# Gated sum of expert outputs: x beside them, two blocks loaded during the walk, TensorE sums two tiles of seven

**Trace summary.** How to read it: one execution, slowest core, us unless ns; L and a number is a source line. 1 busy time by engine, 2 the same in 40 slices (tenths; PEclk the granted TensorE clock), 3 DMA queues, 4 the chain that set the end, 5 groups by cost and what they waited for, 6 DMA issues and landing times. The chain is left out here.

```text
span 3932.3 us, 106711 instructions
## 1 busy us (share of the span) xinstructions
PE 3355.5 (85%) x26264; PEld 2475.4 (63%) x26265; DVE 3287.6 (84%) x8768; ACT 2575.0 (65%) x6779; POOL 2500.4 (64%) x2631
## 2 busy tenths in 40 slices
PE   7998999999999999999999983588888888887622
PEld 3446888888788888788888863455555555555422
DVE  8787999999999999999999988676766666666448
ACT  4547888888788888788888866455555555554311
POOL 0007777777777777677777732377777777777760
PEclk9998999999999999999999995599999999999755
DMA  6648888888888888888888856211111111111148
GB/s 208 227 164 248 253 255 261 257 254 257 248 260 254 260 259 257 245 251 255 258 259 256 258 182 228 63 28 33 31 31 33 33 29 33 33 28 32 23 72 336
DMA packets 369514, 683.50 MB, mean 174 GB/s; under 512 B 70326, under 2 KB 243202, under 8 KB 368898
## 3 DMA queue, kind: packets, MB, share of 16 engines
q0 software_dynamic: 157888, 427.05, 39.5%
q1 hardware_dynamic: 178566, 217.28, 16.3%
q10 hardware_dynamic: 32444, 32.10, 2.7%
HBM read 588.41 MB, written 87.78 MB: 172 GB/s over the span
## 5 line engine op out<-in xcount | busy, mean ns | idle before, releaser
L762 POOL DMA_INDIRECT KV<-kv_d,src_i x1564 | 1478.7, 945 | 816.5 <-issue 468.5
L1425 POOL DMA_INDIRECT re_src<-src_tab_d,rsrc x1024 | 985.3, 962 | 312.3 <-issue 245.2
L1026 PE MATMUL agg_ps<-msg,oh 128*128 128x264 f32 x3512 | 890.8, 397 | 1.8 <-DVE agg_ps L844 1.8
L1026 PEld LDWEIGHTS agg_ps<-msg,oh 128*128 128x128 f32 x3512 | 633.3, 190 | 86.8 <-ACT oh L935 2.0
L979 PE MATMUL Q<-q,ohT 128*128 128x256 bf16 x5328 | 662.1, 274 | 1.6
L921 ACT ACTIVATE square<-iota_b,off 128x128 bf16<-128x128 bf16 x1784 | 569.2, 392 | 0.3
L861 DVE TENSOR_REDUCE lg<-prod 128x32 f32<-128x1024 f32 x443 | 540.4, 1220 | 15.3
L849 DVE TENSOR_TENSOR msg<-KV,weigh_ps 128x1056 f32<-128x1056 f32 x439 | 542.5, 1236 | 8.1 <-issue 6.9
L857 DVE TENSOR_TENSOR prod<-KV,Q 128x1024 f32<-128x1024 f32 x443 | 532.7, 1203 | 18.0 <-POOLq L753 9.1
L979 PEld LDWEIGHTS Q<-q,ohT 128*128 128x128 bf16 x5328 | 492.7, 98 | 62.8 <-issue 0.4
L1654 PE MATMUL ex_y_ps<-ex_w,ex_hid 128*112 128x256 f32 x1792 | 441.2, 390 | 0.0
(11 more groups left out here) (289 smaller groups left out, 5578.7 us busy)
## 6 DMA issues: line engine op xcount, KB each, us to landing
q<-q_d SPq DMA_DIRECT2D x446, 192.0 KB
y_d<-ex_y ACTq DMA_DIRECT2D x56, 448.0 KB
KV<-kv_d,src_i POOLq DMA_INDIRECT x1564
rg_ye<-y_d SPq DMA_DIRECT2D x5, 3584.0 KB, 24.4
re_src<-src_tab_d,rsrc POOLq DMA_INDIRECT x1024
nu_xs<-xs_d SPq DMA_DIRECT2D x6, 2688.0 KB, 12.1
kv_d<-pr_kv SPq DMA_DIRECT2D x49, 260.0 KB, 2.2
xs_d<-pr_xs SPq DMA_DIRECT2D x49, 256.0 KB, 2.3
```

What stands on the lines that cost most here:

```text
L762: pool.indirect_dma_start(out=KV[:, t % (KVR * G), :], out_offset=None, in_=k.kv_d, in_offset=bass.IndirectOffsetOnAxis(ap=k.src_i[:, t:t ...
L1026: m = pe.matmul(agg_ps[:, 0:HEADS * HW], oh32[ring(s, 2)][:, t, :], msg[ring(s, 2)][:, t, :, :].rearrange("p h e -> p (h e)"), start=False ...
L1425: pool.indirect_dma_start(out=gs[:, t % (RING * RG), :], out_offset=None, in_=k.src_tab_d, in_offset=bass.IndirectOffsetOnAxis(ap=k.rsrc[: ...
```

**Timings so far.**

| | us |
|---|---|
| median of 3 runs | 3935.41 |
| the profiled execution's own time | 3934.06 |
| its span | 3932.3 |
| PE, DVE, ACT, POOL busy | 3355.5, 3287.6, 2575.0, 2500.4 |
| GpSimd's gathers `re_src` (1024) | 985.3 busy, 312.3 idle before them |
| last gather issued | 3815.20 |
| VectorE has the gates | 3848.06 |
| VectorE's first gated sum begins | 3848.23 |
| VectorE's last gated sum ends | 3925.07 |

**Computes.**

```python
alpha = ee / (denom[dst] + 1e-16)          # over 131072 edges
agg = segment_sum(h[src] * alpha[:, :, None], dst, M) + b_gat
scores = _layernorm(agg, ...).reshape(M, HEADS, NUM_EXPERTS).mean(1)
topk_s, topk_i = top_k(scores, 2)
w = softmax(topk_s)
out = 0
for ei in range(4):
    g = where(topk_i == ei, w, 0).sum(-1)
    hh = gelu(x @ W1[ei] + b1[ei], approximate=False)
    out = out + g[..., None] * (hh @ W2[ei] + b2[ei])
x = x + out
```

**Patch.**

`y_d` gets a fifth column of 256 values for x, and `x2_d` goes. Block 0 is loaded in five parts of 896 KB, one in each pass of the walk from block 1's on, and the experts of block 1 in four parts in the last block's pass, all issued by ACT. Block 2 is loaded whole, into the room of the expert weights. Later blocks load into slots as those come free; the last block loads, adds and stores in two parts (4 tiles, 3 tiles). `PT` = 2 tiles of each block, instead of one, are summed by TensorE, so VectorE does five.

```diff
-                sp.wait_ge(ok["h"], NB * UPB * FT)
-                for stores in stored:
-                    sp.wait_ge(stores, 16 * (UPB // 2))
-                sp.dma_start(k.ye0, k.y_d[0:CN, :, :]...).then_inc(k.first_in, 16)
-                sp.dma_start(k.o0, k.x2_d[0:CN, :]...).then_inc(k.first_in, 16)
+                sp.wait_ge(ok["evacuated"], NB * UPB * YT)
+                sp.dma_start(k.slot2, k.y_d[2 * CN:3 * CN, :, :]...).then_inc(k.third_in, 16)
...
+                def early(u, step):
+                    if u is None or isinstance(u.block, int) and u.block != NB - 1:
+                        return
+                    if not isinstance(u.block, int):
+                        if step == 9:
+                            e = u.block - 1
+                            for n in stored:
+                                act.wait_ge(n, 16 * (UPB // 2))
+                            act.dma_start(k.xT[:, bass.ds(e, 1), :, :]..., k.y_d[0:CN, bass.ds(e, 1), :]...).then_inc(k.first_in, 16)
+                    elif step % 5 == 3 and step // 5 < NE:
+                        e = step // 5
+                        act.wait_ge(stored[e % 2], 16 * UPB)
+                        act.dma_start(k.spare[:, :, e, :], k.y_d[CN:2 * CN, e, :]...).then_inc(k.second_in, 16)
...
-                for i in range(1, SLOTS):
-                    load(i)
-                for i in range(SLOTS, NB):
-                    sp.wait_ge(stored[i % SLOTS], (i // SLOTS) * 16)
-                    load(i)
+                pair(1)
+                sp.dma_start(slot3[:, :, :, :], rows(3 * CN, 4 * CN)).then_inc(y_in[3], 16)
+                sp.wait_ge(stored[0], 16)
+                sp.dma_start(k.slot0, rows(4 * CN, 5 * CN)).then_inc(k.first_in, 16)
+                sp.wait_ge(stored[1], 16)
+                pair(5)
+                for part, (a, b) in enumerate(((0, SPLIT), (SPLIT, CW))):
+                    sp.wait_ge(stored[2 + part], 16)
+                    sp.dma_start(k.slot2[:, a:b, :, :], rows(LAST * CN + a * P, LAST * CN + b * P)).then_inc(y_in[2 + part], 16)
...
                 def factors(i):
-                    for e in range(NE):
-                        f = act.activation(diag[i % 2][:, e, :], k.ident[:, :], ACT.Copy, scale=k.gates[:, i * CW + VT, e:e + 1])
+                    for t in range(PT):
+                        for e in range(NE):
+                            f = act.activation(diag[i % 2][:, t, e, :], k.ident[:, :], ACT.Copy, scale=k.gates[:, i * CW + VT + t, e:e + 1])
                     f.then_inc(a_ok, 1)
...
                 for i in range(NB):
                     act.wait_ge(summed, i + 1)
-                    act.copy(o[i % SLOTS][:, VT, :], sum_ps[i % 2][:, 0:D]).then_inc(a_ok, 1)
+                    act.copy(o[i][:, VT:CW, :], sum_ps[i % 2][:, :].rearrange("p (t f) -> p t f", f=D)).then_inc(a_ok, 1)
                     if i + 2 < NB:
                         factors(i + 2)
                     store(i)
```

More of the change, by code:

```diff
@@ L81 @@
 SLOTS = 4
+PT = 2
+ROW = CW * (NE + 1) * D
+W2_AT, B2_AT, B1_AT, ROOM = itertools.accumulate((NE * 2 * FF, NE * FT * D, NE * D, NE * FT))
 class Count:
@@ L1134, in turn @@
                     sp.wait_ge(back, i * KB + X2)
-                    sp.dma_start(k.x2_d[bass.ds(i * CN, CN), :].rearrange("(w p) f -> p w f", p=P), x2[s][:, :, :]).then_inc(stored[s], 16)
+                    sp.dma_start(k.y_d[bass.ds(i * CN, CN), NE, :].rearrange("(w p) f -> p w f", p=P), x2[s][:, :, :]).then_inc(stored[s], 16)
                     if not last:
@@ L1440, in _ @@
                     sp.sem_inc(ok["tiles"], RG)
-                sp.wait_ge(ok["h"], NB * UPB * FT)
-                for stores in stored:
-                    sp.wait_ge(stores, 16 * (UPB // 2))
-                sp.dma_start(k.ye0, k.y_d[0:CN, :, :].rearrange("(w p) e f -> p w e f", p=P)).then_inc(k.first_in, 16)
-                sp.dma_start(k.o0, k.x2_d[0:CN, :].rearrange("(w p) f -> p w f", p=P)).then_inc(k.first_in, 16)
+                sp.wait_ge(ok["evacuated"], NB * UPB * YT)
+                sp.dma_start(k.slot2, k.y_d[2 * CN:3 * CN, :, :].rearrange("(w p) e f -> p w e f", p=P)).then_inc(k.third_in, 16)
             @block.vector
@@ L1587, in store @@
                                   y[u.at % 2][:, :, :]).then_inc(stored[u.at % 2], 16)
+                def early(u, step):
[6 more added lines that the diff above has]
+                                act.wait_ge(n, 16 * (UPB // 2))
+                            act.dma_start(k.xT[:, bass.ds(e, 1), :, :].rearrange("p a c n -> p (a c n)").rearrange("p (w f) -> p w f", f=D),
+                                          k.y_d[0:CN, bass.ds(e, 1), :].rearrange("(w p) a f -> p w (a f)", p=P)).then_inc(k.first_in, 16)
+                    elif step % 5 == 3 and step // 5 < NE:
+                        e = step // 5
+                        act.wait_ge(stored[e % 2], 16 * UPB)
+                        act.dma_start(k.spare[:, :, e, :], k.y_d[CN:2 * CN, e, :].rearrange("(w p) f -> p w f", p=P)).then_inc(k.second_in, 16)
                 def body(s, u, third):
@@ L1591, in body @@
                     exps(s + 1)
+                    early(u, u and u.at * 3 + third)
                     if third < 2 and runs(u) and not u.last:
@@ L1709, in route_gates @@
         score = sb("rg_score", [P, NW, NE], F32)
-        ye = [k.ye0] + [sb(f"rg_ye{i}", [P, CW, NE, D], F32)[:, :, :, :] for i in range(1, SLOTS)]
-        o = [k.o0] + [sb(f"rg_o{i}", [P, CW, D], F32)[:, :, :] for i in range(1, SLOTS)]
+        o1 = sb("rg_o1", [P, CW, D], F32)
+        slot3 = sb("rg_slot3", [P, CW, NE + 1, D], F32)
+        ye = [k.by_expert, k.spare] + [t[:, :, 0:NE, :] for t in (k.slot2, slot3, k.slot0)] + [k.spare, k.slot2[:, :, 0:NE, :]]
+        o = [k.by_expert[:, :, NE, :], o1[:, :, :]] + [t[:, :, NE, :] for t in (k.slot2, slot3, k.slot0)] + [o1[:, :, :], k.slot2[:, :, NE, :]]
         diag = k.diag
@@ L1714, in route_gates, with arrived @@
         dve, a_in, a_ok, added, summed = (nc.alloc_semaphore(f"rg_{n}") for n in ("dve", "act_in", "act", "added", "summed"))
-        y_in = [k.first_in] + [nc.alloc_semaphore(f"rg_y_in{i}") for i in range(1, SLOTS)]
+        y_in = [k.first_in, k.second_in, k.third_in, nc.alloc_semaphore("rg_y_in3")]
         stored = [nc.alloc_semaphore(f"rg_stored{i}") for i in range(SLOTS)]
         with nc.Block() as block:
[L1718 to L1722, removed]
+            VT = CW - PT
+            LAST, SPLIT = NB - 1, 4
+            COUNT = ((48 + 16 * (NE + 1),), (16 * NE + 16,), (16,), (16,), (48 + 16 * (NE + 1) + 16,), (16 * NE + 48,), (32, 32))
+            def arrived(eng, i, part=-1):
+                part = part % len(COUNT[i])
+                eng.wait_ge(y_in[(i + part) % SLOTS], COUNT[i][part])
             def diag_made(i):
@@ L1731, in _, with rows, pair @@
             def _(sp):
[L1732 to L1735, removed]
-                for i in range(1, SLOTS):
-                    load(i)
-                for i in range(SLOTS, NB):
-                    sp.wait_ge(stored[i % SLOTS], (i // SLOTS) * 16)
-                    load(i)
+                def rows(a, b):
+                    return k.y_d[a:b, :, :].rearrange("(w p) e f -> p w e f", p=P)
+                def pair(i):
+                    r = rows(i * CN, (i + 1) * CN)
+                    if i > 1:
+                        sp.dma_start(k.spare[:, :, :, :], r[:, :, 0:NE, :]).then_inc(k.second_in, 16)
+                    sp.dma_start(o1[:, :, :], r[:, :, NE, :]).then_inc(k.second_in, 16)
+                pair(1)
[7 more added lines that the diff above has]
+                    sp.dma_start(k.slot2[:, a:b, :, :], rows(LAST * CN + a * P, LAST * CN + b * P)).then_inc(y_in[2 + part], 16)
                 for s in range(SLOTS):
-                    sp.wait_ge(stored[s], 16 * len(range(s, NB, SLOTS)) + (16 if s == (NB - 1) % SLOTS else 0))
+                    sp.wait_ge(stored[s], 16 * len(range(s, NB, SLOTS)) + (32 if s == LAST % SLOTS else 0))
             @block.scalar
@@ L1753, in factors @@
                 def factors(i):
-                    for e in range(NE):
-                        f = act.activation(diag[i % 2][:, e, :], k.ident[:, :], ACT.Copy, scale=k.gates[:, i * CW + VT, e:e + 1])
+                    for t in range(PT):
+                        for e in range(NE):
+                            f = act.activation(diag[i % 2][:, t, e, :], k.ident[:, :], ACT.Copy, scale=k.gates[:, i * CW + VT + t, e:e + 1])
                     f.then_inc(a_ok, 1)
                 def store(i):
[L1759 to L1763, removed]
-                    else:
-                        act.dma_start(out[i * CN:(NW - 1) * P, :].rearrange("(w p) f -> p w f", p=P), o[s][:, 0:CW - 1, :]).then_inc(stored[s], 16)
-                        act.dma_start(out[(NW - 1) * P:N, :], o[s][0:TAIL, CW - 1, :]).then_inc(stored[s], 16)
+                    done = stored[i % SLOTS]
+                    if i < LAST:
```

(53 more changed lines are left out.)

**Estimate beforehand.** DMA was taken to bound the stage behind the routing walk: block 4 starts at 3866, 45 us of transfers land the last load at 3911 to 3913, and a 14 us tail ends at 3929.5 us, range 3921 to 3938.

**Effect.** The edit hardly moved the run time (-0.25%).

The changed kernel takes 3926.56 us (median of 13 runs, 3922.64 to 3930.33); the kernel before took 3935.89 us beside it (13 runs, 3933.78 to 3939.36). The ratio is 0.9975, with a 95% interval of 0.9967 to 0.9982: 9.3 us less.

A forecast was written before the change was run, and what follows sets the result against it.

The forecast's parts named there:

- Step 1: Behind the walk: 8.26 MB less saves 21 us; 20 us of idle DMA before block 4 give back nearly all.
- Step 2: From block 4's start at 3866: 13.8 MB of loads and about 4 MB of stores take 45 us.
- Step 3: Behind the last load: TensorE's two tiles 7.5 us, copy and shorter store 6.5; 14 us instead of 16.8.
- Step 4: In the walk: nine early loads of 0.9 MB could hold up GpSimd's gathers by up to 21 us, 15 giving 3944.

**Why the prediction was right, and where its steps missed.**

The forecast was 3929.5 us, in a range of 3921 to 3938, 6 us under the kernel before. Measured were 3926.56 us, 9.3 us less. The direction and the main mechanism held; the gain was under-estimated by a third. The prediction gave 0.47 to a change within 0.2% and 0.39 to a larger gain; it came out 0.25% faster (0.18 to 0.33), the less likely of the two.

**What made the kernel faster.** The stage behind the routing walk is bound by DMA up to the last block's load, and a tail follows it. From the gates on, the stage takes 74.07 us instead of 84.24 in the profiles, 10.2 less: the last load lands 6.7 us earlier (60.77 us behind the gates for 67.44) and the tail is 3.5 shorter (13.3 for 16.8). The largest part that one run isolates is the loading of blocks 0 and 1 during the walk: 4.4 of these 10.2 us, and by the medians 2.5 of the 9.3. Four kernels, each with more of the change than the one above it, show the parts:

| us | last load, behind the gates | tail | gates to end | under the kernel before, by medians |
|---|---|---|---|---|
| kernel before | 67.4 | 16.8 | 84.2 | |
| x stored beside the expert outputs | 65.2 | 16.8 | 82.0 | 1.4 |
| also the rest of the change, but blocks 0 and 1 loaded behind the walk | 64.4 | 14.1 | 78.5 | 6.4 |
| also blocks 0 and 1 loaded during the walk: the changed kernel | 60.8 | 13.3 | 74.1 | 9.3 |

The last load's time repeats well: 67.1 us with nothing changed but a second tile on TensorE, and 60.7 with the changed kernel's loads and the last block added and stored in one piece. The medians are known less well: by them the third row adds 5.0 us, the most of all, though neither of its two parts that were tried by themselves (the second tile, the last block in two) shows more than 2.0.
- The early loads of blocks 0 and 1. With them moved behind the walk again, in large transfers, the kernel took 3929.08 us, 2.5 more; in its profile the last load landed 3.6 us later. The size fits: 8.26 MB are 20 us at 412 GB/s, and DMA then has nothing to load for some 17 us (from about 3850 to 3866.93), which leaves 3 us by this estimate.
- x stored beside the expert outputs, so that a block is one transfer of long rows. Alone, it landed the last load 2.3 us earlier; the time moved by 1.4 us (3932.77 beside 3934.19, ratio 0.9985 to 1.0003), too little to be told from noise by itself. In the changed kernel only the loads behind the idle stretch can gain by it; how much they do, no run shows.
- The last block in two parts, which shortens the tail. Adding and storing it in one piece made the tail 15.0 us instead of 13.3, though the time rose by only 1.0 us, within the noise. The second tile on TensorE works against it: with one tile and all else as changed, the tail was 11.2.

**Step 1, the idle DMA gives back the moved bytes: right in kind, mis-sized.** The prediction took 8.26 MB, 21 us, out of the stage and put 20 us of idle DMA against it, because block 4 can't load until block 0's store has landed. Loads do pause, from about 3850 to 3866.93, 17 us. The term that was mis-sized is when block 4's load is issued: 17.9 us behind the gates by the prediction (3866 less 3848.1), 13.9 measured. The prediction had ACT make eight diagonals, 2.45 us, between the copy of TensorE's sum and the store. The trace shows the store issued 0.08 us after the copy's end (3862.82 for 3862.16 + 0.58), with seven of the eight diagonals still to come: they did not hold the store up. TensorE was also done by 3862.1, 9.1 us behind the gates, where 10 were allowed, and the store landed in 4.1 us for 4.5. The last load landed 60.8 us behind the gates, where the forecast has 63 to 65 (3911 to 3913 less 3848.1): 2 to 4 us ahead of it, as step 2 took 1.9 of the 4.0 back. That the wait is on the path was shown by holding block 4's load for block 1's store as well: issued 6.8 us later, it made the kernel 3.9 us slower (3930.44), less than one for one.

**Step 2, 45 us from block 4's load to the last one: 1.9 short.** It took 46.9 us. The prediction used the rate of before, 394 GB/s, and put the longer rows at nothing without a reason. With the layout alone changed, the first 46 us of loads ran at 412 GB/s with 4478 packets, where the kernel before had 397 with 7747. In the changed kernel the stretch from 3867 to 3913.5 moved 17.66 MB at 380 GB/s all the same, with a slow start (178 GB/s in the window of block 4's load) and a window at 341 GB/s.

**Step 3, a tail of 14 us: right.** It was 13.3. TensorE's twenty products took 6.3 us, from 3913.80 to 3920.07, as the clock rose within them (eight products took 3.33 us, then 1.89), where 7.5 were allowed.

**Step 4, the gathers are not held up: right.** The nine loads of 0.9 MB could have delayed the gathers by up to 21 us. From first to last gather took 1297.4 to 1297.6 us in four kernels with early loads, and 1296.1, 1296.6, 1296.8, 1298.0 and 1299.2 in five without.

**What was not the cause.** VectorE's shorter queue. With one tile on TensorE instead of two, all else as changed, the kernel took 3925.92 us, as the changed one, though VectorE's first six blocks took 9.6 us each for 8.0: that time is waited away before block 5 (0.65 us of wait left for 9.18). And with two tiles alone, the kernel took 3933.87 us beside 3935.89, ratio 0.9988 to 1.0006, so that no gain at all isn't excluded.

What stays open is the exact share of each part. The medians give the early loads 2.5 us and the profiles 4.4, and single runs of one kernel differ by up to 11 us. Part of that lies ahead of this stage: in the profiles of before, of the changed kernel and of those experiments that leave the gates alone, these were ready between 3848.1 and 3853.0.

**What to carry to other kernels.**

Bytes moved out of a DMA-bound stage are worth only what the buffers let the rest use: list what can load before the first buffer comes free, and count the idle time until then against the saving. Here 20 us of transfers brought 2.5 to 4.4. An engine's share of the work is worth shifting only if it ends the stage: the tile moved to TensorE changed nothing in the time and made the tail 2.1 us longer. Before costing a wait, look in the trace at what the instruction waits for, not at what stands above it in the program: here that was 2.45 us. And what is used together is worth laying out as one long row where DMA is full (2.3 us here by the profile, not clear of noise in the time).

**What the runs showed of the hardware.**

- **Row length at full DMA load.** Loads of 4 KB rows mixed with loads of 1 KB rows moved 397 GB/s, with dips to 350 once a block; 5 KB rows moved 412 GB/s (windows of 46 us) and had no such dips. That the dips are the 1 KB rows is read from this. The Trainium skill, page "DMA: Bandwidth & Descriptors", section "Why small descriptors are slow (HBM only)", names a fixed overhead of a few cycles for each packet. The trace agrees in direction: fewer packets, a higher rate.
- **A store's landing.** With DMA idle, the store of 896 KB issued at 3862.82 had released SyncE by 3866.93, in 4.1 us; among loads, that of block 0 in the kernel before took 11.1 (3857.86 to 3868.98). The Trainium skill, page "DMA: Bandwidth & Descriptors", section "Anatomy of one DMA — SWDGE (gpsimd) path", fits 2.0 us plus the bytes at 436 GB/s, on another issue path; the estimate by it is 4.1 us, and this trace agrees for the idle case alone.
- **Issuing can block.** Nine loads of 1 KB rows and one of 5 KB rows in a row held SyncE for 20.6 us, and put off by 12 us the stage that began behind it, so that the kernel took 3939.23 us. With only block 0's load left there, as one transfer, SyncE was held for 0.4 us and the next stage was not put off. Whether the number of loads, their bytes or their short rows hold the engine was not separated.
- **TensorE's clock.** In the changed kernel TensorE worked without a break from 3855.72 to about 3875, behind more than 20 us of idleness. The granted clock was 0.50 (1.2 GHz) up to 3858, 0.82 in the next window and 1.00 (2.4 GHz) from 3862; the first eight products by diagonals took 3.26 us, the later groups 1.89. After a gap of 8.0 us it was low again at 3883, where the first pair of products took 1.22 us for 0.59.
